# Flamingo block: inputs of batches 2 to 4 turned by 128-byte DMA runs and VectorE instead of TensorE

**Trace summary.** One profiled execution on the slowest core, in us unless ns is written; L12 is line 12 of the kernel. 1 busy time (PEld: TensorE's weight loads), 2 busy tenths in 40 slices (PEclk: granted clock), 3 DMA queues, 4 the chain that ended last, 5 costly groups with the idle time before them and its releaser, 6 DMA issues. The chain is left out here.

```text
span 2247.0 us, 29482 instructions
## 1 busy us (share of the span) xinstructions
PE 2095.2 (93%) x10638; PEld 1762.6 (78%) x10638; DVE 1454.6 (65%) x2123; ACT 1099.3 (49%) x1992; POOL 783.5 (35%) x542
## 2 busy tenths in 40 slices
PE   6999999989999999999999999999999994739995
PEld 4888888878888888778888887788888882737774
DVE  4666667677667666766666667676666774683332
ACT  3555555555555555555555555555555552423332
POOL 1233333323333333333333333233333322154553
PEclk9999999999999999999999999999999996559998
DMA  3444444544544444445444446454444433734556
GB/s 123 111 113 113 113 113 113 150 114 132 123 114 110 119 115 114 132 109 150 115 115 113 113 113 164 106 148 113 117 115 112 112 89 87 255 101 88 106 105 141
DMA packets 175023, 270.13 MB, mean 120 GB/s; under 512 B 24984, under 2 KB 106904, under 8 KB 174816
## 3 DMA queue, kind: packets, MB, share of 16 engines
q1 hardware_dynamic: 162880, 239.24, 42.1%
q0 software_dynamic: 9888, 24.81, 5.6%
q10 hardware_dynamic: 2112, 4.19, 0.6%
HBM read 115.26 MB, written 22.87 MB: 61 GB/s over the span
## 5 line engine op out<-in xcount | busy, mean ns | idle before, releaser
L352 POOL TENSOR_TENSOR pT_lo<-moved,pT_hi 128x512 fp32r<-128x512 f32 x256 | 331.3, 1305 | 691.2 <-ACT pT_hi L384 645.0
L413 ACT ACTIVATE probs<-ps_scores,neg_max 128x1024 f32<-128x1024 f32 x256 | 285.8, 1117 | 149.1 <-DVE neg_max L489 122.9
L489 DVE TENSOR_REDUCE neg_max<-ps_scores 128x1 f32<-128x1024 f32 x256 | 313.2, 1224 | 34.9 <-PE ps_scores L23 24.0
L496 DVE STREAM_TRANSPOSE blocks<-probs 128x1024 f32<-128x1024 f32 x256 | 316.1, 1235 | 0.0
L384 ACT ACTIVATE pT_hi<-moved 128x512 fp32r<-128x512 f32 x512 | 282.0, 624 | 57.6 <-DMA moved<-blocks 53.4
L21 PE MATMUL ps_proj<-wvp_hi,ctxT_hi 128*128 128x256 f32 x1024 | 291.0, 284 | 6.5 <-DVE kT_lo L467 3.9
L23 PE MATMUL ps_proj<-wvp_hi,ctxT_lo 128*128 128x256 f32 x1024 | 290.7, 284 | 0.0
L22 PE MATMUL ps_proj<-wvp_lo,ctxT_hi 128*128 128x256 f32 x1024 | 290.5, 284 | 0.0
L384 ACT ACTIVATE kT_hi<-ps_proj 128x512 fp32r<-128x512 f32 x128 | 76.6, 598 | 298.1 <-PE ps_proj L23 298.0
L467 DVE TENSOR_TENSOR v_lo<-ps_proj,v_hi 128x256 fp32r<-128x256 f32 x256 | 106.1, 414 | 176.6 <-ACT v_hi L384 176.0
L21 PE MATMUL ps_oT<-pT_hi,v_hi 128*128 128x512 f32 x512 | 204.3, 399 | 7.4 <-DVE pT_lo L467 6.9
(11 more groups left out here) (180 smaller groups left out, 4264.7 us busy)
## 6 DMA issues: line engine op xcount, KB each, us to landing
moved<-blocks SPq DMA_DIRECT2D x1024, 128.0 KB, 2.4
wqk_raw<-in_L_xattn_Wq_dram SPq DMA_DIRECT2D x64, 256.0 KB, 3.1
wqk_raw<-in_L_xattn_Wk_dram SPq DMA_DIRECT2D x64, 256.0 KB, 3.3
wv_raw<-in_L_xattn_Wv_dram SPq DMA_DIRECT2D x32, 512.0 KB, 5.1
wo_raw<-in_L_xattn_Wo_dram SPq DMA_DIRECT2D x64, 256.0 KB, 2.6
w_raw<-_ffn_expert_gate_up_dram SPq DMA_DIRECT2D x32, 256.0 KB, 3.5
ctx_raw<-in_ctx_dram SPq DMA_DIRECT2D x4, 1024.0 KB, 5.8
xn<-in_x_dram SPq DMA_DIRECT2D x4, 1024.0 KB, 8.0
```

The lines of the kernel that those rows point to most:

```text
L352: nc.gpsimd.tensor_tensor(out, whole, high.bitcast(F32), ALU.subtract).then_inc(ready, 1)
L413: nc.scalar.activation(probs[:, i % 2], ps_scores[i % 2][:], ACT.Exp, bias=neg_max[:, ring, i:i + 1], accum_out=row_sum[:, ring, i:i + 1]) ...
L489: nc.vector.tensor_reduce(neg_max[:, ring, i:i + 1], ps_scores[i % 2][:], AX_X, ALU.max, negate=True).then_inc(max_ready, 1)
L496: nc.vector.transpose(blocks[:, :, i].rearrange("p c k j -> p k c j"), probs[:, i % 2].rearrange("p (k c j) -> p k c j", c=NB, j=BLK)).the ...
```

**Old kernel.**

- time, median of 3 runs: 2254.1 us (2250.3 to 2257.38)
- profiled execution: time, span: 2248.72 us, 2247.0 us
- TensorE busy: 2095.2 us (93%)
- VectorE, ScalarE, GpSimd busy: 1454.6 (65%), 1099.3 (49%), 783.5 us (35%)
- DMA: 175023 packets, 270.13 MB; main hardware queue 42.1% of 16 engines
- transpose of 128x1024 on VectorE: 1235 ns
- copy of the high part, 128x512, on ScalarE (`pT_hi`): 624 ns
- TensorE transposes from `ctx_raw` and `xn`: x128 and x64
- `moved<-blocks`: 128 KB each, 2.4 us to landing
- stretch 1330 to 1360 us: TensorE busy 30.00 of 30.00 us, VectorE 21.23, ScalarE 16.18, GpSimd 10.10
- stretch 1390 to 1420 us, which holds a preparing slot: TensorE busy 24.45 of 30.00 us, VectorE 22.80, ScalarE 15.47, GpSimd 6.41

**Reference program.**

```python
def _L0_xattn_ref(inputs_q, inputs_kv, Wq, Wk, Wv, Wo):       # Wq, Wk, Wv: 512 x 2048; Wo: 2048 x 512
    q = (inputs_q @ Wq).reshape(b, sq, H, HD) * (1.0 / np.sqrt(HD))    # b 4, sq 512, H 16, HD 128
    k = (inputs_kv @ Wk).reshape(b, skv, H, HD)                        # skv 1024
    v = (inputs_kv @ Wv).reshape(b, skv, H, HD)
    attn = jax.nn.softmax(jnp.einsum('bqhd,bkhd->bhqk', q, k), axis=-1)
    ctx = jnp.einsum('bhqk,bkhd->bqhd', attn, v).reshape(b, sq, H * HD)
    return ctx @ Wo

x = x + jnp.tanh(g_xattn[0]) * _L0_xattn_ref(_layernorm(x, axis=-1), ctx_2048, Wq, Wk, Wv, Wo)
# x: 4 x 512 x 512, ctx_2048: 4 x 1024 x 512, float32
x = x + jnp.tanh(g_ffn[0]) * _L0_ffn_ref(_layernorm(x, axis=-1), router_gate, expert_gate_up, expert_down)
# _L0_ffn_ref: softmax router over 8 experts, the best 2 of each row, silu(gate) * up, down, weighted sum
```

**Modification.** For batches 2 to 4 the context and the normalized rows come into `stage` as pieces: runs of 32 elements (128 bytes), laid so that a blockwise 32x32 transpose by VectorE (`flip`) completes the turn. The rows are normalized two slots into a batch and stored to DRAM (`xn_rows`) for it. Four DMAs of 64 KB each are issued after the block moves in each of the slots 0 to 11 of a batch; six flips stand in slots 8 to 13; the twelve splits into high (ScalarE) and low parts (VectorE 4, GpSimd 8) stand in slots 14 and 15. The last slot of a batch has no fills and keeps the ordinary order. The first batch still goes through TensorE's transposes, now into six banks (four of the scores, one of the values' product, one of the output) in an order of its own, and its first context half is loaded in two DMAs. The keys' second half and the queries keep one buffer instead of two. All loops are written out over every slot.

```diff
+    ctx_pieces = ctx_in.rearrange("b (f a j) (k c i) -> b f c k j a i", f=2, j=32, c=PIECES, i=32)
+    xn_rows = nc.dram_tensor("xn_rows", [SQ, D], F32, kind="Internal").ap()
+    xn_v = xn_rows.rearrange("(t p) d -> p t d", p=P)
+    xn_pieces = xn_rows.rearrange("(a j) (k c i) -> c k j a i", j=32, c=PIECES, i=32)
...
-        ctx_raw = sb("ctx_raw", [P, ST // 2, D])
-        xn = sb("xn", [P, QT, D])
+        stage = sb("stage", [P, 3, QT, D])
+        xn = stage[:, 2]
...
-        kT = halves("kT", [P, 2, SK])
-        qT = halves("qT", [P, 2, SQ])
+        kT_first = halves("kT_first", [P, 2, HALF])
+        kT_second = halves("kT_second", [P, HALF])
+        qT = halves("qT", [P, SQ])
...
-        CTX_0, CTX_1, ROWS = ([("fill", KT * part + f) for f in range(KT)] for part in range(3))
...
-        PREP_STEPS = [("wv", 0), ("norm", 0), ("s", 0), ("e", 0), ("s", 1), ("e", 1), ("o", 0), *CTX_0[0:2],
...
+        FIRST_STEPS = [("fill", 0), ("fill", 1), ("fill", 2), ("fill", 3), ("split", 0), ("ln_stats", (0, 1, 2, 3)),
+                       ("k", 0), ("wv", 0), ("ln_aggr", 0), ("ln_std", 0), ("v", 0), ("v", 1), ("ln_rstd", 0),
+                       ("ln_rows", (0, 1, 2, 3)), ("fill", 4), ("fill", 5), ("v", 2), ("fill", 6), ("fill", 7), ("v", 3),
+                       ("fill", 8), ("fill", 9), ("q", 0), ("fill", 10), ("fill", 11), ("k", 1), ("wqk", 0)]
+
+        FILL_SOURCE = [("ctx", 0), ("x", 0), ("ctx", 1)]
+        CONV_SOURCE = [("ctx", 0), ("ctx", 1), ("x", 0)]
+        LOW_ON_DVE = (2, 3, 6, 7)
+        LOW_ON_POOL = (0, 1, 4, 5, 8, 9, 10, 11)
+
+        PREPARATION = {
+            1: [(("q", 0), [("ln_stats", (0, 1))]), (("v", 2), [("ln_stats", (2, 3))])],
+            2: [(("k", 0), [("ln_aggr", 0)]), (("t", 0), [("ln_std", 0)]),
+                (("q", 0), [("ln_rstd", 0), ("ln_rows", (0, 1))]), (("v", 2), [("ln_rows", (2, 3))])],
+            **{8 + part: [(("k", 0), [("flip", part)])] for part in range(6)},
+            14: [(("t", 0), [("high", 0), ("high", 1), ("high", 2), ("high", 3), ("low", 0), ("low", 1)]),
+                 (("q", 0), [("low", 2)]), (("v", 2), [("low", 3)])],
+            15: [(("e", 0), [("high", 4), ("high", 5), ("low", 4), ("low", 5)]),
+                 (("k", 0), [("high", 6), ("high", 7), ("low", 6), ("low", 7)]),
+                 (("t", 0), [("high", 8), ("high", 9), ("high", 10), ("high", 11), ("low", 8), ("low", 9), ("low", 10)]),
+                 (("pv", 0), [("low", 11)])]}
...
+        fill_banks = [ps_scores[0][:, 0:512], ps_scores[0][:, 512:1024], ps_scores[1][:, 0:512], ps_scores[1][:, 512:1024],
+                      ps_oT[:], ps_out[:]]
...
+            steps = list(FIRST_STEPS if filling(n) else STEPS)
+            if next_batch(n) is not None:
+                for before, added in PREPARATION.get(n % H, []):
+                    place = steps.index(before)
+                    steps[place:place] = added
...
+            def load_pieces(n):
+
+                b, r = next_batch(n), n % H
+                if r in (0, 4):
+
+                    if b == 1:
+                        sp.wait_ge(fill_done, FILLS)
+                    else:
+                        sp.wait_ge(conv_low_dve, len(LOW_ON_DVE) * (b - 1))
+                        sp.wait_ge(conv_low_pool, len(LOW_ON_POOL) * (b - 1))
+                if r == 0:
+                    sp.dma_start(xn, x_v[b]).then_inc(x_loaded, 16)
+                if r < 2 * PIECES:
+                    half, c = r // PIECES, r % PIECES
+                    with nc.allow_non_contiguous_dma(reason="blocks of 32 columns"):
+                        for k in range(KT):
+                            sp.dma_start(stage[32 * c:32 * (c + 1), half, k].rearrange("p (a i) -> p a i", i=32),
+                                         ctx_pieces[b, half, c, k]).then_inc(pieces_loaded[half], 16)
+                if r == 3:
+                    sp.wait_ge(xn_ready, QT * (b + 1))
+                    if b > 1:
+                        sp.wait_ge(pieces_loaded[2], 16 * PIECES * KT * (b - 1))
+                    sp.dma_start(xn_v, xn).then_inc(xn_stored, 16)
+                if 2 * PIECES <= r < 3 * PIECES:
+                    c = r % PIECES
+                    sp.wait_ge(xn_stored, 16 * b)
+                    with nc.allow_non_contiguous_dma(reason="blocks of 32 columns"):
+                        for k in range(KT):
+                            sp.dma_start(stage[32 * c:32 * (c + 1), 2, k].rearrange("p (a i) -> p a i", i=32),
+                                         xn_pieces[c, k]).then_inc(pieces_loaded[2], 16)
+
+            def slot(n, ring):
...
+                    if kind == "split":
+                        split_wqk(-1)
+                    elif kind == "low" and i in LOW_ON_POOL:
+                        low(operand(CONV_SOURCE, i)[3][1], staged(i), operand(CONV_SOURCE, i)[3][0],
+                            conv_high, FILLS * (next_batch(n) - 1) + i + 1, conv_low_pool)
+                    elif kind == "wv":
...
+                        act.wait_ge(fill_done, i + 1)
+                        high(operand(FILL_SOURCE, i)[3][0], fill_banks[i % len(fill_banks)], fill_high)
+                    elif kind == "high":
+                        b = next_batch(n)
+
+                        act.wait_ge(flipped, 6 * (b - 1) + i // 2 + 1)
+
+                        if i < KT:
+                            act.wait_ge(proj_done, units_before(n) + unit_index(n, ("k", 0)) + 1)
+                        else:
+                            act.wait_ge(proj_done, units_before(n))
+                        high(operand(CONV_SOURCE, i)[3][0], staged(i), conv_high)
+
+            over_slots(slot)
 
...
+                    elif kind == "flip":
+                        b = next_batch(n)
+                        dve.wait_ge(pieces_loaded[i // 2], 16 * PIECES * KT * b)
+                        part = stage[:, i // 2, 2 * (i % 2):2 * (i % 2) + 2].rearrange("p k s -> p (k s)")
+                        nc.vector.transpose(part, part).then_inc(flipped, 1)
+                    elif kind == "low" and i in LOW_ON_DVE:
+                        dve.wait_ge(conv_high, FILLS * (next_batch(n) - 1) + i + 1)
+                        high, out = operand(CONV_SOURCE, i)[3]
+                        low(out, staged(i), high, conv_low_dve)
+
...
+                    elif kind == "fill" and (i == 0 or i >= KT):
+                        source, half, k, _ = operand(FILL_SOURCE, i)
+                        rows = xn if source == "x" else stage[:, half]
+                        if i == 0:
+
+                            for part in range(2):
+                                pe.wait_ge(ctx_loaded[part], 16)
+                                for f in range(KT):
+                                    for t in (2 * part, 2 * part + 1):
+                                        ins = pe.transpose(fill_banks[f][:, t * P:(t + 1) * P], rows[:, t, f * P:(f + 1) * P], ident[:])
+                                    if part:
+                                        ins.then_inc(fill_done, 1)
+                        else:
+                            if k == 0 and source == "ctx":
+                                pe.wait_ge(ctx_loaded[2], 16)
+                            elif k == 0:
+                                pe.wait_ge(xn_ready, QT)
+                            if i >= len(fill_banks):
+                                pe.wait_ge(fill_low, i - len(fill_banks) + 1)
+                            for t in range(QT):
+                                ins = pe.transpose(fill_banks[i % len(fill_banks)][:, t * P:(t + 1) * P],
+                                                   rows[:, t, k * P:(k + 1) * P], ident[:])
+                            ins.then_inc(fill_done, 1)
+
```

More of the change, by code:

```diff
@@ L49, in attention @@
     FILLS = 2 * KT + KT
+    PIECES = P // 32
     BLK = 32
@@ L120, in attention @@
         gate_ready = sem("gate_ready")
-        ctx_loaded = sem("ctx_loaded")
+        ctx_loaded = [sem(f"ctx_loaded{i}") for i in range(3)]
         x_loaded = sem("x_loaded")
+        pieces_loaded = [sem(f"{name}_pieces_loaded") for name in ("ctx_first", "ctx_second", "x")]
+        xn_stored = sem("xn_stored")
+        flipped = sem("flipped")
+        conv_high = sem("conv_high")
+        conv_low_dve = sem("conv_low_dve")
+        conv_low_pool = sem("conv_low_pool")
         acc_moved = sem("acc_moved")
@@ L200, in attention, with unit_index, proj_bank @@
-        FILLED = {("k", 0): KT, ("q", 0): 2 * KT, ("k", 1): FILLS, **{("v", t): KT for t in range(VT)}}
+        def unit_index(n, step):
+            return kinds(FIRST_STEPS if filling(n) else STEPS, "k", "q", "v").index(step)
+        def proj_bank(n, ring, step):
+            return ps_proj[(ring + 1 + unit_index(n, step)) % 2]
+        fill_banks = [ps_scores[0][:, 0:512], ps_scores[0][:, 512:1024], ps_scores[1][:, 0:512], ps_scores[1][:, 512:1024],
+                      ps_oT[:], ps_out[:]]
@@ L202, in units_before, with kq_units, operand, staged @@
```

(130 more changed lines are left out.)

122 lines of the change are left out of this document (39 added, 83 removed).

**Estimate beforehand.** The prediction took TensorE to bound the kernel in the attention stage. It summed 2254 - 37.5 (preparing slots) - 8 (first slot) + 6 (copies) + 1 (128-byte pieces) to about 2216 us, range 2204 to 2234.

**Effect.** The edit saved 1.2% of the run time.

| | before | after |
|---|---|---|
| time, median | 2252.2 us (2250.3 to 2257.38, 4 runs) | 2227.24 us (2223.4 to 2228.83, 4 runs) |
| span of the profiled execution | 2247.0 us | 2221.7 us |

The ratio is 0.9883, with a 95% interval of 0.986 to 0.9906: 1.2% faster. The forecast was 2216 us.

The account below looks back on a forecast made before the run.

Parts of the forecast that it names:

- The surplus of the preparing slots: Attention stage, three slots that prepare a batch: 40.3 us each, 12.5 over ordinary ones; removing this surplus saves 37.5 us.
- the transposes and the waits for banks: Preparing slots: the 12.5 us surplus is 48 TensorE transposes and waits for banks between them, such as 1.49 us for xT_lo.
- VectorE's transposes cost nothing: Six VectorE transposes of 1.24 us per batch, each alone in a slot where VectorE idled 2.15 us, should cost nothing.
- The concentrated copies: Last two slots of a batch: four ScalarE copies in a row, 2.5 us, delay the v unit's bank; 6 us in all.
- The 128-byte pieces: DMA queue behind the block moves: 2,048 more packets a slot, finished before the next slot's moves; 1 us charged.
- the strongest danger: Slow 128-byte packets hold back moves and weights in 36 slots: 72 us lost, about 2281 us; slower overall had chance 0.05.
- The first slot: Start of the kernel: six banks and value projections filling the gaps make it some 8 us shorter.

**Why the prediction held in its time and not in all its steps.**

The kernel turns the inputs of batches 2 to 4 by DMA and VectorE instead of TensorE, and became 25 us faster (2227.24 against 2252.2 us, ratio 0.9883, interval 0.986 to 0.9906), where 2216 us was forecast with a range of 2204 to 2234. The main cause is the one forecast: the three slots that prepare a batch (a slot is one head in steady flow, 27.83 us) took 42.94, 44.95 and 42.86 us with TensorE's transposes in them and take 29.00, 29.21 and 29.20 without, 43.3 us less. A third of that is lost again in a place where nothing was expected: 14.3 us in three slots in which VectorE waits for pieces that are issued too late. That the time still fell into the range is in part luck. Against the forecast, 9.8 us more came out of the preparing slots (a surplus of 47.3 us where 37.5 were forecast), while 14.3 us were lost to the late pieces and the first slot gave 1.3 us where 8 were forecast.

- **The surplus of the preparing slots, forecast as 12.5 us each.** The mechanism was right, the size too small: it is 15.1, 17.1 and 15.0 us over an ordinary slot. The forecast took the 63 slot times as 60 ordinary ones and three preparing ones, but the last two, with less work, take 22.17 and 20.58 us. That took 12.9 us off the surplus (27.83 less each of the two); the other slots, a few of them 0.2 to 1.3 us over 27.83 us, gave 3.0 us of it back.
- **What the surplus consists of: the transposes and the waits for banks.** The transposes alone are the small part. With three quarters of them left out of the kernel before, the three slots fell only from 130.75 to 127.28 us, and the time stayed (ratio 0.9995, interval 0.9985 to 1.0005). In the first of them TensorE worked 4.0 us less and idled 2.9 us more. Each fill (four transposes into one of two banks) has to be copied by ScalarE and subtracted by VectorE before its bank can be filled again; waits for such subtractions were 4.3 us of this slot before and 6.6 us with the transposes left out. So the gain comes from taking the fills out of TensorE's list together with their round trip, and not from saving the transposes. How much of it is the round trip, the wait for the normalized rows (1.1 us) and the slot's own order of steps, which went too, no run separates.
- **VectorE's transposes cost nothing, since each stands where the engine idled 2.15 us.** This step failed. A place was checked for room on the engine, and not for when its input is there. The fifth transpose of a batch stands in slot 12, while its last pieces are issued at the end of slot 11, behind 10.04 us of issuing sixteen block moves (the DMAs that carry the turned blocks of the probabilities). It waited 4.69 us, and since VectorE works its list in order, the output's bank came free late and TensorE idled 2.9 to 4.0 us in three slots, and those took 32.71, 34.75 and 30.84 us instead of about 28, 14.3 us lost. With the fifth transpose a slot later, the sixth behind it and the DMAs as they were, the three slots were ordinary (27.81 to 27.83 us) and the kernel took 2208.9 us, ratio 0.9829. With the transposes in place and the last pieces issued ahead of the moves they were ordinary too, and it took 2207.17 us, ratio 0.9817. The change itself is at 0.9883. The Trainium skill, "TensorE: Matmul & The Clock Gate", section "Architectural detail: the array is 16× 32×32, not 1× 128×128", calls ScalarE's and VectorE's queues strict first-in-first-out; the trace agrees, as the subtraction of the keys started 1.17 us after the waiting transpose, though its copy had been done since 380.58 us.
- **Part of that loss is the clock.** After idling 3.5 and 4.0 us TensorE came back with its matmuls 0.43 us apart (1.2 GHz), the granted clock of those 10 us being 0.83 and 0.66, and the slots lost 4.9 and 6.9 us. After 2.9 us it stayed at 1.00, matmuls 0.23 us apart (2.4 GHz), and the slot lost 3.0. So 1.4 and 2.9 us were lost beyond the idle time itself where the clock fell, and 0.1 us where it didn't.
- **The concentrated copies, forecast to cost 6 us in all.** They cost 6.5: the last two slots of three batches (14 and 15 in the first) stand at 28.6 to 29.2 us. The reason given was a late bank for the values, behind four copies on ScalarE ahead of the keys' copy. The trace shows that wait in both, 0.75 us in slot 14 and 0.45 us in slot 15, where another 0.43 us is a wait for the output's bank. With the four copies moved behind the keys' copy, slot 14 became ordinary (27.81 to 27.84 us), but slot 15 grew to 29.95, where the queries now waited for GpSimd's last subtraction; the sum stayed at 6.3 us. So the reason is shown for slot 14, and slot 15 has no room for the copies in either place.
- **The 128-byte pieces, forecast to cost 1 us, and as the strongest danger 72 us.** The slots that carry them take 27.83 us as before; at most 1.2 us in two pairs of slots, where the sums are stored and reloaded, can be theirs, and a slot that exchanges sums without pieces loses 1.3 us in both kernels. About 74,500 more packets on the two hardware queues together took 45.9% of 16 engines' 2221.7 us against 42.7% of 2247.0, which works out at an estimate of 13 ns of one DMA engine for each, or, for 2,048 packets over 16 engines, under 2 us a slot. The Trainium skill, "DMA: Bandwidth & Descriptors", section "Why small descriptors are slow (HBM only)", names a fixed cost for each packet. The trace agrees so far as more packets took more time of the DMA engines, 13 ns each; it does not separate the fixed part. But for those two pairs nothing of it reached TensorE in the slots that carry the pieces.
- **The first slot, forecast to be 8 us shorter.** This step failed as well: the first scores started at 48.28 us, against 47.94. The first projection did start earlier (14.30 against 18.66 us), but the value weights are now split behind it, so TensorE waited 4.14 us for them; in the stretch from 15 to 30 us its granted clock was 0.77, against 1.00 before. With that split ahead of the first projection the first scores started at 42.59 us, 5.4 us ahead of the kernel before. So the order of the splits decided whether the earlier start came to anything; what the six banks give by themselves no run shows. The repeated times could not resolve that gain (ratio 0.988, interval 0.986 to 0.99, against 0.9883), and it is shown by the trace alone.

The terms together, in microseconds of the span: -43.3 (preparing slots), +14.3 (late pieces), +2.6 (the slots ahead of them), +1.3 (all other slots), -1.3 (start), and +1.2 in the untouched stages behind, which is, within rounding, the -25.3 between the two spans, 2247.0 and 2221.7. In the seven traces of the two kernels and five variants of them those stages took 356.4 to 360.0 us, so no cause is claimed for the last term.

**What to carry to other kernels.**

When work is moved onto an engine that has idle time, check two things for each place: that the engine is free, and that the input is there by then, counted from its issue with everything ahead of it in the same issuing queue. Cutting TensorE's own work in a stage that runs through two banks gives little as long as the round trip of copy and subtraction stays; taking the stage out of TensorE's list gave 40.7 us here, with the copies and subtractions paid elsewhere already taken off. And an average over slots should be taken without the short slots at the end, or better from the start times of one instruction that runs once a slot.

**What the runs showed of the hardware that was not expected.**

- A DMA of 64 KB in 512 runs of 128 bytes lands about as soon as a block move of 128 KB: the median from issue to landing is 2.5 us for the context's 96 and 2.4 us for the 1024 block moves. The four of slot 11 were issued from 378.69 to 381.50 us, and the transpose that waited for them started at 383.15. Sixteen block moves take 10.04 us to issue, 0.63 us each, and that was the longest part of the delay.
- Idle times of TensorE that differ by half a microsecond cost very different amounts: 2.9, 3.5 and 4.0 us of idle time made slots longer by 3.0, 4.9 and 6.9 us. The idle time alone does not set the price. Two other runs kept the late pieces, one with the value weights split first and one with the four copies moved: their six slots idled 3.1 to 3.9 us and grew by 4.8 to 5.6 us. In one of them, 3.12 us of idle time cost 4.8 us: TensorE came back with matmuls 0.23 us apart and they fell to 0.43 us apart only 1.3 us later.
